# A conditioned transformer block on eight cores: the feed-forward gate is made behind the last projection and applied to the output, and ACT normalises one tile

## The chip, the cores and the metric

The kernel runs on the eight cores of one Trainium2 chip, one launch. The time is device microseconds of the slowest core. Each core works alone: TensorE (PE) multiplies matrices into PSUM, VectorE (DVE), ScalarE (ACT) and Pool (GpSimd) do the elementwise work, and SyncE (SP) issues every DMA.

## The reference

Four sequences of 512 tokens, 256 channels, 16 heads of 16 channels, in float32. `c` is one condition vector per sequence.

```python
ada = silu(c) @ w_ada + b_ada
sh_msa, sc_msa, g_msa, sh_mlp, sc_mlp, g_mlp = split(ada, 6)
h = ln(x, ln1_w, ln1_b) * (1 + sc_msa) + sh_msa
x = x + gamma1 * g_msa * attention(h)      # q, k, v scaled by gamma_qkv; softmax; projection
h = ln(x, ln2_w, ln2_b) * (1 + sc_mlp) + sh_mlp
mlp = gelu(h @ w_fc1 + b_fc1) @ w_fc2 + b_fc2
x = x + gamma2 * g_mlp * mlp
```

## The kernel before

Two cores share a sequence. Each takes all 512 tokens for keys and values and 256 of its own (two tiles of 128) for queries, output and feed-forward. Every engine has its own instruction stream, written by hand, and works through it in order; semaphores join the streams. The list ORDER, made by `attention_order`, sets the order of the middle part for all of them.

The start: SyncE loads x, the first blocks of w_ada (shift and scale of the first norm), the weights for the first q and k units (`wqk`), then everything else. After the norm, TensorE makes q and k units; units that need other partitions are spread by a placing product ("place") or by small DMAs into KP and QP (`rows_in_place[2]` and `rows_in_place[3]` for head groups 2 and 3).

Attention has 16 steps, four for each head group g. A step has scores (into banks ST, later also MX), exponentials on ACT, and the values product. The maxima for the softmax are 16 further products ("max", L464, two matmuls each into two of the four MX banks), numbered 0 to 15, four for each group. DVE reduces each (L863, `nm`). When a group's four are done, DVE splits them (`max_split`, `ms`), TensorE turns them ("max_turn", L519, into bank W) and DVE adds them into QP (L869), which the group's scores wait for. The table MAXIMA_BY says how many maxima have been issued by the end of each step. From step LATE_STEP on the scores alternate between the ST banks and MX[2], MX[3]; the first scores that use those MX banks wait until all 16 maxima are reduced:

```python
if u == 2 * LATE_STEP + 2:
    pe.wait_ge(maxed, G * QT * PAIRS)
```

At the end of each group ACT copies the values (`o_copy`, OS), TensorE turns them (`o_turn`, into W, L569) and DVE divides by the sums (`o_norm`, AQ). The turn of maxima of group g and the turn of outputs share bank W, so the former waits for `o_norm` of two groups before.

Both gates, g_msa and g_mlp, are one product of 512 columns (stage "gates", step 3, L372 into W); ACT copies it (L717), and Pool adds the bias, multiplies by gamma and folds the first gate into w_proj (`wpg`) and the second into w_fc2. For TensorE's full-precision products weights and activations are split into a high and a low part (`w2_high`, `w2_low`, `H2H`); Pool splits w_fc1 and six of the eight tiles of w_fc2, DVE the other two (`split_w2`, L772 to L776).

After the last projection DVE takes mean and variance of both tiles in MX[0] and MX[1], normalises both (L911), TensorE makes shift and scale of the second norm ("ada", L361) and four warm-up products (L378), turns the tiles, and ACT and DVE write `H2H` and `H2`. DVE makes the low halves of H2 (L926) and XB, which is the residual plus `gbias2` (L931, waits for `bias2_ready`). TensorE makes eight hidden tiles (L608; from the fifth on they reuse bank MX[2], and it first waits for w_fc2's splits and for XB), ACT applies gelu (L756), and the output product (L619) ends in MX[0] and MX[1], to which DVE adds XB (L941).

Of the kernel before, what the change touches and what calls it, by code (L numbers as in the profile page):

```python
# [59 lines left out]
def attention_order():  # L60
# [20 lines left out]
    for s in range(STEPS):  # L81
# [13 lines left out]
        if kt == 2 and g == G - 1:  # L95
# [4 lines left out]
              ("o_turn", G - 1), ("o_norm", G - 1), ("proj", 0), ("proj", 1), ("a_turn", 1), ("last_proj",), ("ada",)]  # L100
# [11 lines left out]
BESIDE = {0: (("take", KQ_LAST), ("v", 2)), 1: (("v", 3),), 3: (("gates",),)}  # L112
MAXIMA_BY = (7, 8, 8, 10, 11, 12, 12, 14, 15, 16)
# [33 lines left out]
def block_program(nc, x, cols, rows, w_qk, w_v, w_proj, w_fc1, w_fc2, w_ada, out):  # L147
    with ExitStack() as ctx:
# [6 lines left out]
        def sem(name):  # L155
            return ctx.enter_context(nc.semaphore(name))
# [37 lines left out]
        gates = sb("gates", [P, 2, C])  # L194
        gate1, gate2 = gates[:, 0, :], gates[:, 1, :]
# [28 lines left out]
        TURN2_BANKS = [(ST[0], ST[1]), (MX[2], O)]  # L224
        FC1_BANKS = [W, MX[3], ST[0], ST[1], MX[2], O]
# [12 lines left out]
        wfirst_in, wqk_in, wv_in = map(sem, ("wfirst_in", "wqk_in", "wv_in"))  # L238
# [16 lines left out]
        w1_split, w2_split, w2_rest_split = sem("w1_split"), sem("w2_split"), sem("w2_rest_split")  # L255
# [56 lines left out]
        def _(sp):  # L312
# [8 lines left out]
            for first, last, landed in ((0, K_MID, wfirst_in), (K_MID, UNITS, wqk_in)):  # L321
                sp.dma_start(wqk[:, :, first * P:last * P], qk[:, :, first * P:last * P]).then_inc(landed, 16)
# [33 lines left out]
        def _(pe):  # L356
# [62 lines left out]
            for stage, *a in ORDER:  # L419
                if stage == "project":  # L420
# [13 lines left out]
                    if u < HALVED:  # L434
                        pe.wait_ge(wfirst_in, 16)
# [58 lines left out]
                if stage == "gates":  # L494

                    pe.wait_ge(silu_ready, 2)
                    pe.wait_ge(ada_rest_in, 16)
                    pe.wait_ge(max_copied, 2)
# [137 lines left out]
            pe.wait_ge(w2_rest_split, FT - W2_BY_POOL)  # L636
# [14 lines left out]
        def _(act):  # L651
# [17 lines left out]
            load_table(ACT.Exp)  # L669
# [27 lines left out]
            for stage, *a in ORDER:  # L697
# [62 lines left out]
        def _(dve):  # L760
# [7 lines left out]

            def split_w2(m):
                dve.wait_ge(w2_in, 16)  # L770
                dve.wait_ge(bias2_ready, 1)
                link(dve.tensor_tensor(w2[:, m, :], w2[:, m, :], gate2[:, :], ALU.mult))  # L772
                dve.wait_ge(rows_in_place[2], 16 * 12)
                dve.wait_ge(rows_in_place[G - 1], 16 * 12)
                link(dve.tensor_copy(w2_high[:, m, :], w2[:, m, :]))
                dve.tensor_tensor(w2_low[:, m, :], w2[:, m, :], w2_high[:, m, :].bitcast(F32),  # L776
                                  ALU.subtract).then_inc(w2_rest_split, 1)
# [60 lines left out]
            for stage, *a in ORDER:  # L838
# [26 lines left out]
                if stage == "max_turn":  # L865
# [4 lines left out]
                    if g == G - 1:  # L870
                        split_w2(W2_BY_POOL)
# [10 lines left out]
                if stage == "o_norm":  # L882
# [10 lines left out]
                    if g == G - 2:  # L893
                        split_w2(FT - 1)
# [234 lines left out]
```

## Time and profile before

| | |
|---|---|
| time, median of 3 runs | 81.20 us (81.11 to 81.61) |
| the profiled execution | 81.12 us |
| its span on the slowest core (5) | 79.4 us |
| spans of cores 0 to 7 | 79.0, 78.6, 79.3, 79.1, 78.6, 79.4, 78.7, 79.0 us |
| mean granted clock of TensorE | 1.000 on seven cores, 0.998 on core 4 |
| busy, share of the span | PE 89%, DVE 66%, ACT 62%, Pool 60% |
| chain that ended last | PE 66%, DVE 9%, DMA 8%, ACT 8% |

The span runs from the first to the last instruction of a core; 1.7 us of the time lie outside it. The chain is the work followed back from the last instruction, at each step to what released it. A busy share counts work that lies beside other work too.

### The profile page before, as it was taken

The page shows a single profiled execution, that of the slowest core. Times are in us where ns is not written, and L with a number is a line of the kernel's source. Part 1 is how long each engine was busy: PE and PEld are TensorE (multiplying, and loading weights), DVE is VectorE, ACT ScalarE, POOL GpSimd, SP SyncE. Part 2 cuts the span into 40 slices and gives each one's busy share as a digit, 9 for nine tenths or more (in the row PEclk, how much of TensorE's full clock was granted, in tenths as well). Part 3 has the DMA queues.
Part 4 walks back from the last instruction along what each step waited for, and adds up shares of the span by engine and source line. Part 5 has one row for each costly group of instructions (what it writes and reads, how often), then busy time and mean ns, then how long its engine had stood idle before and what let it go on. Part 6 is the DMA issues. An engine that isn't in the chain of part 4 may idle for free.

```text
span 79.4 us, 1572 instructions; the slowest of 8 cores (78.6 to 79.4 us)
## 1 busy us (share of the span) xinstructions
PE 70.5 (89%) x520; PEld 51.4 (65%) x520; DVE 52.3 (66%) x113; ACT 49.3 (62%) x96; POOL 47.8 (60%) x96
## 2 busy tenths in 40 slices
PE   1999599999999898999988989899989979999960
PEld 1998496636967476544545454444359959999950
DVE  0358729748969899397777995979045897355240
ACT  5054748986953399556855575798690870999000
POOL 5988995299190007999999999999997000000000
DMA  0779999999999632212000000000000000000012
GB/s 8 139 173 198 282 304 361 311 298 260 315 356 336 181 105 70 83 50 90 17 0 0 4 0 0 8 0 0 0 0 0 0 0 0 8 0 0 0 48 84
DMA packets 5543, 8.12 MB, mean 102 GB/s; under 512 B 800, under 2 KB 4256, under 8 KB 5536
## 3 DMA queue, kind: packets, MB, share of 16 engines
q1 hardware_dynamic: 5536, 8.03, 34.2%
q8 instruction: 4, 0.07, 0.3%
q14 instruction: 3, 0.02, 0.1%
HBM read 6.59 MB, written 0.26 MB: 86 GB/s over the span
## 4 chain that ended last, share of the span: by engine, by line
PE 66%; DVE 9%; DMA 8%; ACT 8%; SPq 3%; issue 2%; ACTq 0%
DMA wada<-in_w_ada 8%; PE MX L619 7%; PE O L553 7%; PE ST L535 6%; PE W L446 4%; PE MX L464 4%; PE ST L436 3%; DVE nm L863 3%; ACT PB L727 3%; PE MX L608 3%; PE MX L367 3%; PE W L372 2%; PE W L519 2%; PE W L361 2%; PE O L436 2%
## 5 line engine op out<-in xcount | busy, mean ns | idle before, releaser
L863 DVE TENSOR_REDUCE nm<-MX 128x2 f32<-128x1024 f32 x16 | 18.9, 1219 | 2.5 <-PE MX L464 2.4
L535 PE MATMUL ST<-QP,KP 64*128 64x256 f32 x52 | 7.9, 324 | 1.3 <-DVE QP L869 0.6
L727 ACT ACTIVATE PB<-ST 128x512 f32<-128x512 f32 x14 | 7.6, 602 | 1.7 <-PE ST L535 1.5
L1009 POOL TENSOR_TENSOR w_low<-FULL,UH 128x256 fp32r<-128x256 f32 x5 | 3.6, 747 | 8.3 <-ACT FULL L688 8.3
L727 ACT ACTIVATE FULL<-ST 128x512 f32<-128x512 f32 x12 | 6.5, 595 | 3.3 <-PE ST L535 3.2
L535 PEld LDWEIGHTS ST<-QP,KP 64*128 64x128 f32 x52 | 5.1, 185 | 5.3 <-issue 2.9
L378 PE MATMUL W<-ident 128*128 128x128 f32 x34 | 6.5, 374 | 1.6 <-POOL ident L956 1.6
L378 PEld LDWEIGHTS W<-ident 128*128 128x128 f32 x34 | 6.3, 286 | 1.6 <-POOL ident L956 1.6
L464 PE MATMUL MX<-KP,QP 64*128 64x512 f32 x32 | 6.4, 428 | 0.1
L619 PE MATMUL MX<-w_high,UH 128*128 128x256 f32 x32 | 6.2, 282 | 0.0
L1027 POOL TENSOR_TENSOR w_low<-w,w_high 128x256 fp32r<-128x256 f32 x8 | 5.6, 725 | 0.2
L935 DVE TENSOR_TENSOR UH<-U,UH 128x256 fp32r<-128x256 f32 x8 | 3.4, 426 | 3.4 <-ACT U L756 3.4
L657 ACT ACT_TABLE_LOAD x4 | 5.1, 1283 | 0.1
L619 PEld LDWEIGHTS MX<-w_high,UH 128*128 128x128 f32 x32 | 5.1, 188 | 0.0
L1050 POOL TENSOR_TENSOR w<-w,gates 128x256 f32<-128x256 f32 x6 | 4.7, 790 | 0.0
L1052 POOL TENSOR_TENSOR w_low<-w,w_high 128x256 fp32r<-128x256 f32 x6 | 4.4, 738 | 0.5
L553 PE MATMUL O<-FULL,VA 128*32 128x256 f32 x64 | 4.5, 388 | 0.0
L619 PE MATMUL MX<-w_low,UH 128*128 128x256 f32 x16 | 4.5, 280 | 0.0
L802 DVE BATCH_NORM_STATS2 st<-X 128x6 f32<-128x256 f32 x4 | 1.7, 418 | 4.1 <-DMA X<-in_x 4.1
L553 PE MATMUL O<-PB,VA 128*32 128x256 f32 x64 | 4.3, 385 | 0.0
L1001 POOL TENSOR_TENSOR w_low<-wqk,w_high 128x128 fp32r<-128x128 f32 x6 | 2.6, 453 | 2.3 <-ACT w_high L675 2.3
L464 PEld LDWEIGHTS MX<-KP,QP 64*128 64x128 f32 x32 | 2.9, 184 | 1.7 <-DVE KP L848 0.8
(207 smaller groups left out, 180.8 us busy)
## 6 DMA issues: line engine op xcount, KB each, us to landing
wada<-in_w_ada SPq DMA_DIRECT2D x1, 1024.0 KB, 12.0
w<-in_w_fc SPq DMA_DIRECT2D x2, 512.0 KB, 14.3
w<-in_w_fc SPq DMA_DIRECT2D x1, 1024.0 KB, 18.1
RW<-in_rows SPq DMA_DIRECT2D x1, 896.0 KB, 14.1
X<-in_x SPq DMA_DIRECT2D x4, 128.0 KB, 3.6
wada<-in_w_ada SPq DMA_DIRECT2D x2, 256.0 KB, 5.7
wqk<-in_w_qk SPq DMA_DIRECT2D x1, 512.0 KB, 7.9
KP<-UH SPq DMA_DIRECT2D x8, 64.0 KB, 3.6
```

The costliest lines, as they stand in the source:

```text
L378: pe.matmul(bank[:, 0:P], ident[:, :], ident[:, :], start=True, stop=True)
L436: mm = pe.matmul(bank, wqk[:, k, u * P:(u + 1) * P], HT[:, k, 0:n], start=(k == 0), stop=(k == KT - 1))
L464: mm = pe.matmul(MX[2 * (n % 2) + e], q_rows(g, e, pair, HALF_ROWS)[:, t * P:(t + 1) * P], k_rows(g, e, pair, HALF_ROWS), start=True, stop ...
L535: mm = pe.matmul(bank, k_rows(g, e, pair, HALF_ROWS)[:, kt * P:(kt + 1) * P], q_rows(g, e, pair, HALF_ROWS), start=True, stop=True)
L553: mm = pe.matmul(O[VW * j:VW * (j + 1), 0:NQ], VA[:, kt, head_of(g, e, pair), :], probabilities(s)[:, PAIRS * e + pair, :], start=(kt == 0 ...
L619: mm = pe.matmul(MX[t][:, 0:C], UH[:, h, m, t * P:(t + 1) * P], (w2_high, w2_low)[w][:, m, :], start=(m == 0 and part == 0), stop=(m == FT ...
L657: act.activation(warm[:, :], ident[:, 0:1], function)
L727: act.activation(probabilities(s)[:, PAIRS * e:PAIRS * (e + 1), :].rearrange("p j n -> p (j n)"), score_bank(u)[:, :], ACT.Exp).then_inc(e ...
L863: dve.tensor_reduce(nm[:, g % 2, t, pair:GH:PAIRS], both, AX.X, ALU.max, negate=True).then_inc(maxed, 1)
L1027: ins = pool.tensor_tensor(w1_low[:, k, c:c + C], w1[:, k, c:c + C], w1_high[:, k, c:c + C].bitcast(F32), ALU.subtract)
L1050: link(pool.tensor_tensor(w2[:, m, :], w2[:, m, :], gate2[:, :], ALU.mult))
L1052: ins = pool.tensor_tensor(w2_low[:, m, :], w2[:, m, :], w2_high[:, m, :].bitcast(F32), ALU.subtract)
```

## The change

The gate product is cut in two. The half for the attention stays in step 3, 256 columns wide. The half for the feed-forward is made after the last projection and "ada", into MX[3]; ACT copies it, Pool adds bias and gamma, and DVE multiplies the output of the second product by it before it adds XB. w_fc2 is split as it comes from HBM, all eight tiles on Pool; DVE's two splits and all multiplications by the gate in w_fc2 are gone, and `gbias2` is made after the gate. ACT normalises the second of the two tiles in the second norm, with an offset `off` from DVE. The warm-ups there go from four to one. The gelu table is loaded after ACT has written H2, the exponential's table at "place" and no longer at the start. `wqk`'s first DMA is issued as two halves with a semaphore each. MAXIMA_BY issues the maxima up to one step earlier, and LATE_STEP goes from 10 to 8. Names of semaphores and tiles that follow from this are left out below.

```diff
-BESIDE = {0: (("take", KQ_LAST), ("v", 2)), 1: (("v", 3),), 3: (("gates",),)}
-MAXIMA_BY = (7, 8, 8, 10, 11, 12, 12, 14, 15, 16)
+BESIDE = {0: (("take", KQ_LAST), ("v", 2)), 1: (("v", 3),), 3: (("gate", 0),)}
+MAXIMA_BY = (7, 8, 9, 11, 12, 12, 14, 15, 16)
...
-LATE_STEP = 10
+LATE_STEP = 8
...
-WARM_INPUTS, WARM_NORM1, WARM_NORM2 = 16, 1, 4
+WARM_INPUTS, WARM_NORM1, WARM_NORM2 = 16, 1, 1
...
+        GATE_BANKS = (W, MX[3])
...
-            for first, last, landed in ((0, K_MID, wfirst_in), (K_MID, UNITS, wqk_in)):
+            for first, last, landed in ((0, 2, wfirst_in[0]), (2, K_MID, wfirst_in[1]), (K_MID, UNITS, wqk_in)):
...
-                    of_both = wada[:, :, :].rearrange("p k (s c) -> p k s c", c=C)[:, :, G_MSA:G_MLP + 1:G_MLP - G_MSA, :]
-                    products(W[:, :].rearrange("p (s c) -> p s c", s=2), lambda k: silu_wide[:, k, :],
-                             lambda k: of_both[:, k, :, :]).then_inc(gate_done, 1)
+                    m = a[0]
+                    if m == 0:
+                        pe.wait_ge(silu_ready, 2)
+                        pe.wait_ge(ada_rest_in, 16)
+                        pe.wait_ge(max_copied, 2)
+                    c0 = (G_MLP if m else G_MSA) * C
+                    products(GATE_BANKS[m][:, 0:C], lambda k: silu_wide[:, k, :],
+                             lambda k: wada[:, k, c0:c0 + C]).then_inc(gate_done, 1)
...
-            keep_warm(WARM_NORM2, MX[3])
+            keep_warm(WARM_NORM2, O)
             for t in range(QT):
-                pe.wait_ge(normed2, t + 1)
+                if t == 0:
+                    pe.wait_ge(normed2, 1)
+                else:
+                    pe.wait_ge(act_normed, 2)
...
+            pe.wait_ge(gate_raw, 2)
             keep_warm(WARM_TURNED, MX[3])
...
-            load_table(ACT.Exp)
...
                 if stage == "place":
+                    load_table(ACT.Exp)
...
             deviations(QT, 2)
-            load_table(ACT.Gelu_apprx_tanh)
+            act.wait_ge(scales_ready, 2)
+            act.activation(NRM[:, 1, :], MX[1][:, 0:C], ACT.Identity, bias=off[:, 1:2],
+                           scale=rs[:, 1:2]).then_inc(act_normed, 1)
+            act.wait_ge(gate_done, 2)
+            act.activation(gate2[:, :], GATE_BANKS[1][:, 0:C], ACT.Copy).then_inc(gate_raw, 1)
             act.wait_ge(affine, 2)
...
+            load_table(ACT.Gelu_apprx_tanh)
             for m in range(FT):
...
-                    if g == G - 1:
-                        split_w2(W2_BY_POOL)
...
-                    if g == G - 2:
-                        split_w2(FT - 1)
...
-            for t in range(QT):
-                dve.tensor_scalar(NRM[:, t, :], MX[t][:, 0:C], mv[:, t, 0:1], rs[:, t:t + 1],
-                                  ALU.subtract, ALU.mult).then_inc(normed2, 1)
+            dve.scalar_tensor_tensor(out=off[:, 1:2], in0=mv[:, 1, 0:1], scalar=-1.0, in1=rs[:, 1:2],
+                                     op0=ALU.mult, op1=ALU.mult).then_inc(scales_ready, 1)
+            dve.tensor_scalar(NRM[:, 0, :], MX[0][:, 0:C], mv[:, 0, 0:1], rs[:, 0:1],
+                              ALU.subtract, ALU.mult).then_inc(normed2, 1)
...
-                dve.tensor_tensor(Y[:, t, :], MX[t][:, 0:C], XB[:, t, :], ALU.add).then_inc(y_ready, 1)
+                link(dve.tensor_tensor(Y[:, t, :], MX[t][:, 0:C], gate2[:, :], ALU.mult))
+                dve.tensor_tensor(Y[:, t, :], Y[:, t, :], XB[:, t, :], ALU.add).then_inc(y_ready, 1)
...
-            for m in range(W2_BY_POOL):
-                link(pool.tensor_tensor(w2[:, m, :], w2[:, m, :], gate2[:, :], ALU.mult))
+            for m in range(FT):
                 link(pool.tensor_copy(w2_high[:, m, :], w2[:, m, :]))
                 ins = pool.tensor_tensor(w2_low[:, m, :], w2[:, m, :], w2_high[:, m, :].bitcast(F32), ALU.subtract)
             ins.then_inc(w2_split, 1)
+            pool.wait_ge(gate_raw, 2)
+            link(pool.tensor_tensor(gate2[:, :], gate2[:, :], RW[:, ROW_AMLP, :], ALU.add))
+            link(pool.tensor_tensor(gate2[:, :], gate2[:, :], RW[:, ROW_G2, :], ALU.mult))
+            pool.tensor_tensor(gbias2[:, :], gate2[:, :], RW[:, ROW_B2, :], ALU.mult).then_inc(bias2_ready, 1)
```

On TensorE, from the scores of step 2 to the maxima of step 4, there stood (L464 are maxima, L553 the values, L519 the turn of maxima, L372 the gate product):

```order
L535 MATMUL ST<-QP,KP 128x256 x4
L553 MATMUL O<-PB,VA 32x256 x8
L519 MATMUL W<-ident,ms 128x128 x4
L535 MATMUL ST<-QP,KP 128x256 x4
L464 MATMUL MX<-KP,QP 128x512 x4
L372 MATMUL W<-wada,silu_wide 128x512 x2
L535 MATMUL ST<-QP,KP 128x256 x4
L464 MATMUL MX<-KP,QP 128x512 x2
```

and there stands now:

```order
L536 MATMUL ST<-QP,KP 128x256 x4
L463 MATMUL MX<-KP,QP 128x512 x2
L554 MATMUL O<-PB,VA 32x256 x8
L520 MATMUL W<-ident,ms 128x128 x4
L536 MATMUL ST<-QP,KP 128x256 x4
L463 MATMUL MX<-KP,QP 128x512 x4
L371 MATMUL W<-wada,silu_wide 128x256 x2
L536 MATMUL ST<-QP,KP 128x256 x4
L463 MATMUL MX<-KP,QP 128x512 x2
```

One maximum (two matmuls) has moved ahead of the values and the turn, and the gate product is half as wide.

On TensorE, from the scores of step 6 to step 9, there stood:

```order
L535 MATMUL ST<-QP,KP 128x256 x4
L553 MATMUL O<-PB,VA 32x256 x8
L519 MATMUL W<-ident,ms 128x128 x4
L535 MATMUL ST<-QP,KP 128x256 x4
L464 MATMUL MX<-KP,QP 128x512 x4
L535 MATMUL ST<-QP,KP 128x256 x4
L464 MATMUL MX<-KP,QP 128x512 x2
L553 MATMUL O<-FULL,VA 32x256 x8
L535 MATMUL ST<-QP,KP 128x256 x4
L464 MATMUL MX<-KP,QP 128x512 x2
```

and there stands now:

```order
L536 MATMUL ST<-QP,KP 128x256 x4
L463 MATMUL MX<-KP,QP 128x512 x2
L554 MATMUL O<-PB,VA 32x256 x8
L520 MATMUL W<-ident,ms 128x128 x4
L463 MATMUL MX<-KP,QP 128x512 x2
L536 MATMUL ST<-QP,KP 128x256 x4
L463 MATMUL MX<-KP,QP 128x512 x2
L536 MATMUL ST<-QP,KP 128x256 x4
L463 MATMUL MX<-KP,QP 128x512 x2
L554 MATMUL O<-FULL,VA 32x256 x8
L536 MATMUL MX<-QP,KP 128x256 x4
```

The four maxima of group 3 have moved: the first stands before the values and the turn of group 2's maxima, the last before the values of steps 6 and 7; the scores of step 9 (the last row) now go to the MX banks, the turn of outputs follows them.

On ACT, from the square root's small activation to the first gelu, there stood (`warm` and ACT_TABLE_LOAD are a table load, H2H and HT are H2):

```order
L657 ACTIVATE warm<-ident 128x1
L741 ACTIVATE AT<-MX,vb,PC 128x128
L661 ACTIVATE dev<-mv,eps 128x2
L657 ACT_TABLE_LOAD
L657 ACTIVATE warm<-ident 128x1
L749 ACTIVATE H2H<-ST,LAB 128x128
L749 ACTIVATE H2H<-MX,LAB 128x128
L749 ACTIVATE HT<-ST,LAB 128x128
L749 ACTIVATE HT<-MX,LAB 128x128
L756 ACTIVATE UH<-W,PC 128x256
```

and there stands now:

```order
L661 ACTIVATE warm<-ident 128x1
L745 ACTIVATE AT<-MX,vb,PC 128x128
L665 ACTIVATE dev<-mv,eps 128x2
L749 ACTIVATE NRM<-MX,off,rs 128x256
L752 ACTIVATE gate<-MX 128x256
L757 ACTIVATE H2H<-ST,LAB 128x128
L757 ACTIVATE H2H<-MX,LAB 128x128
L757 ACTIVATE HT<-ST,LAB 128x128
L757 ACTIVATE HT<-MX,LAB 128x128
L661 ACT_TABLE_LOAD
L661 ACTIVATE warm<-ident 128x1
L765 ACTIVATE UH<-W,PC 128x256
```

The gelu table's load has moved behind the four H2 rows, and one normalisation and the copy of the second gate have come in ahead of them.

## Rows read from the trace of the kernel before

**Rows 1.** Chain of waits, core 5: start us, us, what.
```profile
3.60 6.35 DMA wada<-in_w_ada
...
12.29 1.10 PE W L436 x4
...
34.41 1.93 PE W L372 x4
...
36.77 0.23 PE MX L464 x2
...
38.77 1.24 DVE nm L863
...
62.43 0.95 PE MX L378 x8
...
76.82 0.42 DVE AQ L941
```

**Rows 2.** Timeline, core 0, first projection: start, us, engine, line [idle before].
```profile
11.95 0.45 PE L436 MATMUL W<-HT,wqk 128*128 128x256 f32 x1 [0.61 <-DMA wqk<-in_w_qk]
```

**Rows 3.** Timeline, core 5, ACT: placing of rows, table load, first gelu.
```profile
24.91 0.69 ACT L708 ACTIVATE KP<-ST,spare 128x512 fp32r<-128x512 f32 x1 [2.02 <-PE ST L416]
...
61.83 1.28 ACT L657 ACT_TABLE_LOAD   x1
...
63.12 0.20 ACT L657 ACTIVATE warm<-ident 128x1 f32<-128x1 f32 x1
...
67.50 0.47 ACT L756 ACTIVATE UH<-W,PC 128x256 fp32r<-128x256 f32 x1 [1.88 <-PE W L608]
```

**Rows 4.** Timeline, core 5, attention steps 2 to 10.
```profile
33.55 0.69 DVE L869 TENSOR_TENSOR QP<-QP,W 128x512 fp32r<-128x512 f32 x1 [1.20 <-PE W L519]
...
36.37 0.60 ACT L717 ACTIVATE gates<-W 128x512 f32<-128x512 f32 x1 [1.31 <-PE W L372]
...
41.51 0.63 PE L519 MATMUL W<-ident,ms 128*128 128x128 f32 x4 [0.35 <-DVE AQ L891]
...
42.85 4.81 DVE L863 TENSOR_REDUCE nm<-MX 128x2 f32<-128x1024 f32 x4
...
45.65 0.51 PE L535 MATMUL ST<-QP,KP 64*128 64x256 f32 x4
...
46.25 1.09 ACT L727 ACTIVATE PB<-ST 128x512 f32<-128x512 f32 x2
...
47.81 1.07 PE L553 MATMUL O<-PB,VA 128*32 128x256 f32 x16
...
49.05 0.63 PE L519 MATMUL W<-ident,ms 128*128 128x128 f32 x4 [0.16 <-DVE AQ L891]
```

**Rows 5.** Timeline, core 5, SyncE: last placing transfers of group 3.
```profile
35.81 1.20 SPq L340 DMA_DIRECT2D QP<-w_low  x2
```

**Rows 6.** Instructions of tile QP: its DMAs' time to landing.
```profile
DMA to landing us min/median/max: 2.0/2.2/4.3
```

**Rows 7.** Timeline, core 5, second norm.
```profile
62.63 0.99 DVE L911 TENSOR_SCALAR NRM<-MX,mv,rs 128x256 f32<-128x256 f32 x2
...
63.92 0.16 DVE L786 TENSOR_TENSOR LAB<-scaled_wb,rest 128x4 f32<-128x4 f32 x1
...
64.12 0.46 ACT L749 ACTIVATE H2H<-ST,LAB 128x128 fp32r<-128x128 f32 x1 [0.79 <-PE O L597]
```

**Rows 8.** Timeline, core 5: Pool beside DVE, H2's low halves, TensorE behind them.
```profile
50.22 0.73 POOL L1052 TENSOR_TENSOR w_low<-w,w_high 128x256 fp32r<-128x256 f32 x1
...
50.32 0.91 DVE L772 TENSOR_TENSOR w<-w,gates 128x256 f32<-128x256 f32 x1
...
65.72 0.76 DVE L926 TENSOR_TENSOR H2H<-HT,H2H 128x256 fp32r<-128x256 f32 x2 [0.24 <-ACT HT L749]
...
66.94 0.31 PEld L608 LDWEIGHTS W<-H2H,w_high 128*128 128x128 f32 x2
...
68.02 0.40 PE L608 MATMUL MX<-H2H,w_high 128*128 128x256 f32 x2
```

More of the change, by code:

```diff
@@ L99, in attention_order @@
     order += [("values", STEPS - 2), ("base", 0), ("values", STEPS - 1), ("o_copy", G - 1), ("base", 1),
-              ("o_turn", G - 1), ("o_norm", G - 1), ("proj", 0), ("proj", 1), ("a_turn", 1), ("last_proj",), ("ada",)]
+              ("o_turn", G - 1), ("o_norm", G - 1), ("proj", 0), ("proj", 1), ("a_turn", 1), ("last_proj",), ("ada",), ("gate", 1)]
     return order
@@ L111 @@
            ("place_rows",), ("max_turn", 0), 1)
-BESIDE = {0: (("take", KQ_LAST), ("v", 2)), 1: (("v", 3),), 3: (("gates",),)}
-MAXIMA_BY = (7, 8, 8, 10, 11, 12, 12, 14, 15, 16)
+BESIDE = {0: (("take", KQ_LAST), ("v", 2)), 1: (("v", 3),), 3: (("gate", 0),)}
+MAXIMA_BY = (7, 8, 9, 11, 12, 12, 14, 15, 16)
 ORDER = attention_order()
-LATE_STEP = 10
-WARM_INPUTS, WARM_NORM1, WARM_NORM2 = 16, 1, 4
+LATE_STEP = 8
+WARM_INPUTS, WARM_NORM1, WARM_NORM2 = 16, 1, 1
 WARM_TURNED = 2
-W2_BY_POOL = 6
 SAME = 64
@@ L193, in block_program @@
         AQ, AT = sb("AQ", [P, QT, C]), sb("AT", [P, KT, NQ])
-        gates = sb("gates", [P, 2, C])
-        gate1, gate2 = gates[:, 0, :], gates[:, 1, :]
+        gate1, gate2 = sb("gate1", [P, C]), sb("gate2", [P, C])
         gbias1, gbias2 = sb("gbias1", [P, C]), sb("gbias2", [P, C])
@@ L237, in block_program @@
         ada_rest_in = sem("ada_rest_in")
-        wfirst_in, wqk_in, wv_in = map(sem, ("wfirst_in", "wqk_in", "wv_in"))
+        wfirst_in = [sem("w_of_slot_0_in"), sem("w_of_slot_1_in")]
+        wqk_in, wv_in = map(sem, ("wqk_in", "wv_in"))
         wp_in, w1_in, w2_in = map(sem, ("wp_in", "w1_in", "w2_in"))
@@ L254, in block_program @@
         weighted1, biased = sem("weighted1"), sem("biased")
-        w1_split, w2_split, w2_rest_split = sem("w1_split"), sem("w2_split"), sem("w2_rest_split")
+        w1_split, w2_split = sem("w1_split"), sem("w2_split")
         weights_high, weights_low = [sem("w_qk_high"), sem("w_v_high")], sem("weights_low")
@@ L434, in _ @@
                     if u < HALVED:
-                        pe.wait_ge(wfirst_in, 16)
+                        pe.wait_ge(wfirst_in[u // 2], 16)
                         mm = pe.matmul(bank, wqk[:, k, u * P:(u + 1) * P], HT[:, k, 0:n],
@@ L493, in _ @@
                     values_of(t)
[L494 to L498, printed above, removed]
-                    of_both = wada[:, :, :].rearrange("p k (s c) -> p k s c", c=C)[:, :, G_MSA:G_MLP + 1:G_MLP - G_MSA, :]
-                    products(W[:, :].rearrange("p (s c) -> p s c", s=2), lambda k: silu_wide[:, k, :],
-                             lambda k: of_both[:, k, :, :]).then_inc(gate_done, 1)
+                if stage == "gate":
+                    m = a[0]
[6 more added lines that the diff above has]
+                             lambda k: wada[:, k, c0:c0 + C]).then_inc(gate_done, 1)
                 if stage == "ada":
@@ L635, in _ @@
             pe.wait_ge(w2_split, 1)
-            pe.wait_ge(w2_rest_split, FT - W2_BY_POOL)
             pe.wait_ge(x1_biased, QT)
@@ L714, in _ @@
                     copy_values(a[0])
-                if stage == "gates":
+                if stage == "gate" and a[0] == 0:
                     act.wait_ge(gate_done, 1)
-                    act.activation(gates[:, :, :].rearrange("p s c -> p (s c)"), W[:, :], ACT.Copy).then_inc(gate_raw, 1)
+                    act.activation(gate1[:, :], W[:, 0:C], ACT.Copy).then_inc(gate_raw, 1)
                 if stage == "scores":
@@ L767, in link @@
                 dve.wait_ge(dve_step, steps[0])
[L769 to L777, printed above, removed]
             def add_shift(m, columns):
@@ L1042, in _ @@
             ins.then_inc(biased, 1)
-            link(pool.tensor_tensor(gate2[:, :], gate2[:, :], RW[:, ROW_AMLP, :], ALU.add))
-            link(pool.tensor_tensor(gate2[:, :], gate2[:, :], RW[:, ROW_G2, :], ALU.mult))
             pool.wait_ge(w2_in, 16)
-            pool.tensor_tensor(gbias2[:, :], gate2[:, :], RW[:, ROW_B2, :], ALU.mult).then_inc(bias2_ready, 1)
             pool.wait_ge(rows_in_place[2], 16 * 12)
             pool.wait_ge(rows_in_place[G - 1], 16 * 12)
-            for m in range(W2_BY_POOL):
-                link(pool.tensor_tensor(w2[:, m, :], w2[:, m, :], gate2[:, :], ALU.mult))
+            for m in range(FT):
                 link(pool.tensor_copy(w2_high[:, m, :], w2[:, m, :]))
```

## Prediction

> **What bounds the kernel now.** I read the spans of the cores first: core 5 is the slowest with 79.4 us, and the page and the rows below are its own. Then the chain of waits [rows 1], to see which engine each stretch waits for. Its first long piece is the transfer of a block of w_ada, which lands at 3.60 + 6.35 = 9.95 us; from the first projection at 12.29 on it is TensorE nearly all the way, broken by VectorE in the attention steps (a maximum reduction of 1.24 at 38.77) and in the second norm, and closed by one VectorE addition of 0.42 at 76.82. The timeline of the attention steps [rows 4] shows the two places where TensorE stands for VectorE: 0.35 at 41.51 and 0.16 at 49.05, each time ahead of a turn of maxima. The profiled execution took 81.12 us, 0.08 under the median of 81.20; I sum against it and add 0.08 at the end. A measurement of this kernel can tell a change from none at about 1%, 0.81 us.
>
> **The change part by part.**
>
> **Start.** wqk's first DMA becomes two. Core 5 starts its projection behind the w_ada block, not behind wqk, so nothing moves there; core 0 waits 0.61 for wqk [rows 2], but with a span of 79.0 it has 0.4 to spare before it is the slowest. SyncE gets one more issue, about 0.6 by half of the pair in [rows 5], ahead of all later loads; the first to feel it are the splits of the w_qkv remainders behind the first projections. I take 0, bounds -0.2 and +0.3, half of that issue. The exponential's table load goes from the start to the placing of rows. ACT idles 2.02 there before 24.91, and a load and the one-column activation behind it are 1.28 and 0.20 [rows 3]: covered, 0, with 0.5 to spare; without cover up to 1.5 on TensorE's way.
>
> **Attention.** The gate product on TensorE falls from 512 to 256 columns: the wide one holds the chain for 1.93 at 34.41, and four 256-column pieces took 1.10 at 12.29 [rows 1]; half of the wide one is 0.97. I take 0.9 saved. One pair of maximum matmuls (number 8) moves ahead of it, into step 2: +0.23 by the pair at 36.77. So the scores of step 4 come 0.67 earlier. ACT's copy of the gate shrinks from 0.60 [rows 4] to the 0.47 of a 256-column activation [rows 3], another 0.13, since the exponentials follow it at once: -0.80. On DVE the reduction of maximum 8 (1.24) falls into its 1.20 of idleness before the addition at 33.55 [rows 4], so group 2 is reduced one reduction earlier. At the turn of maxima of step 6 TensorE carries maximum 12 as well (+0.23) and sheds its 0.35 of waiting: 0.80 - 0.23 + 0.35 = 0.92 earlier, 40.6 instead of 41.51. Behind it DVE has three reductions instead of four: from 42.85 - 0.92 = 41.93, three times 1.20 (4.81 over four) end at 45.55.
>
> There the new wait stands: with LATE_STEP 8 the scores of step 9, not of step 11, wait for all sixteen reductions. Queued behind them on TensorE are the turn of group 1's outputs, the scores of step 10 and the values of 8 and 9; ACT's exponentials of step 9 wait for them. They start at 45.6 against 45.65: the whole 0.9 is used up at this point. It returns, since before TensorE got there early and then waited for the same reductions at its next turn. DVE's tail (last reduction 47.66, turn at 49.05) is now two microseconds earlier, and TensorE's own chain counts: scores at 45.6, exponentials 0.60 later for 1.09 [rows 4], so 47.3, half of a values pair of 1.07, so 47.85, turn at 47.9 against 49.05. From there both orders are alike. I take **-1.1**; the bounds are -1.45 (0.97 and both waits, 0.35 and 0.16) and -0.4 (0.9 less two pairs of 0.23: nothing of DVE's gain gets through).
>
> The two waits for rows placed by DMA (maxima 8 and 12) come earlier too. Group 3's last transfer is issued at 35.81 + 0.60 = 36.4 and takes 2.2 in the median [rows 5, 6], so 38.6; TensorE is at maximum 12 at about 39.3 (40.6 less a values pair of 1.07 and its own 0.23): cover 0.7.
>
> **w_fc2.** Pool splits eight tiles without multiplying, at most 0.73 for each of two operations. Even from 50.22, where it was at the first tile before [rows 8], that is 11.7 us, done by 62, needed at 68. DVE loses two splits that no chain piece rests on: 0.
>
> **Second norm.** DVE loses one of two normalisations (half of 0.99) and gets a small operation like the 0.16 of [rows 7]: its scales for the hidden layer are ready at 64.08 - 0.33 = 63.75. ACT normalises tile 1 from 62.8 and copies gate2, twice 0.47 to 0.60: 63.75 to 64.0. TensorE makes the second gate half and one warm-up where four warm-ups took 0.95 [rows 1]: 0.97 to 1.10 and 0.24, so the transposes start 0.25 to 0.4 later, but the second pair no longer waits for DVE. ACT's first H2H stood at 64.12; I take 63.9: **-0.2**, bounds -0.35 and +0.2. The gelu table, loaded behind H2 now, needs 1.28 and 0.20 out of an idle 1.88 [rows 3]: 0, with 0.4 to spare.
>
> **The gate's vector work** now begins only here, at 63.8, when gate2 is copied: three linked Pool operations of 0.73 [rows 8], about 0.8 apart, to 66.2. Behind them wait DVE's two XB additions and, behind those, TensorE's fifth hidden tile at 68.02: the additions take 0.8, so there is 0.8 to spare. But DVE's low halves of H2 (0.76 for two at 65.72, some 0.2 earlier now) meet the second and third of them. What such a meeting costs is seen at 50.32: DVE's product of two SBUF tensors took 0.91, from start to 0.28 behind the end of Pool's operation (50.22 + 0.73 = 50.95). So a low half begun at 65.5 ends at 66.2 + 0.28 = 66.5 and the next at 66.9, where TensorE wants both at 66.94 - 0.2 = 66.74: **+0.2**, bounds 0 and +0.4. The Trainium skill ("SBUF — State Buffer", section "SBUF: two separate sides") says the same against this change: a VectorE instruction with two SBUF inputs and a GpSimd instruction that reads SBUF take turns, whole instruction by whole instruction. By that page alone the XB additions, which read PSUM and one SBUF tensor, would not be held; the sum would stay as it is.
>
> **Output.** After the last matmul DVE multiplies (0.42, like the row at 76.82 [rows 1]) and then adds; the last tile's DMA waits for both: **+0.45**, bounds 0.4 and 0.55, nothing beside it.
>
> Sum: -1.1 - 0.2 + 0.2 + 0.45 = -0.65, 81.12 - 0.65 = 80.47, and with the 0.08 about **80.5 us**.
>
> **The rivals.** *TensorE alone sets the attention* (30%): the reductions are done before step 9 and the low halves meet nothing: -1.45 - 0.3 + 0.4, about 79.9. For it: DVE has idle 1.20 to put to use. Against: three reductions behind the turn fill DVE without a gap up to the new wait. *The new wait bites* (10%): the reduction of maximum 12, now ahead of the QP addition on DVE, keeps that addition where it was. Three reductions then end at 42.85 + 3.6 = 46.45, the scores of step 9 start 0.8 late, the turn gains 0.3: +0.15, about 81.3. *Rows land late* (5%), the slower side: transfers into QP took up to 4.3 [rows 6]; from 36.4 that is 40.7, TensorE stops 1.4 at maximum 12 with the values of 4 and 5 and the turn queued behind it: about 81.9. From a landing at 39.95 on the kernel is slower than before; the median lands 1.3 earlier. *Table loads show* (3%): if ACT stood still for as long again behind each load, the placing would come 2.76 - 2.02 = 0.7 late and the first gelu 0.9, most of which the hidden tiles cover: with 0.3 for it about 81.5. The row at 61.83 ends at 63.11 and its activation follows at once [rows 3], against it. The Trainium skill ("ScalarE: Activation LUTs", section "What ACT_TABLE_LOAD costs") adds a drain of about 1.38 us to each switch; the trace shows none here.
>
> **How the numbers follow.** The forecast holds 48%, from 80.1 to 80.9 (its likeliest part); the rivals 30, 10, 5 and 3; 4% is for a loss that I name nowhere. Faster by over 1% (under 80.39): the first rival and a quarter of the forecast, 0.42. Slower by over 1% (over 82.0): half of the late rows and the unnamed, 0.07. The rest, 0.51, lies within 1%. Range: 79.8 to 81.4, which takes in the bounds of the unknown costs up to the new wait's rival and leaves out the late rows, the table loads, the unnamed and the low edge of the first rival.
>
> **What would show it.** The gate product at 34 takes about 1.0; the turn of step 6 starts near 40.6 without a wait for DVE; the scores of step 9 wait about half a microsecond for a reduction; the turn of step 10 starts near 47.9; DVE's first low half of H2 lasts longer than 0.42 with a Pool operation beside it; two linked DVE operations close the kernel. It would be wrong if another core's transfers set the slowest start, if maximum 12 waits for a DMA, or if XB is late for the fifth tile.

## The result, and the profile after

The changed kernel takes 82.73 us in the median (82.38 to 83.29) against 81.22 in the same measurement: a ratio of 1.020 with the interval 1.014 to 1.026. It is slower by 1.5 us; 80.5 was forecast and the range ended at 81.4. In each of its four executions one to four of the eight cores had a mean granted clock of only 0.975 to 0.979. (The ratios here compare executions in the faster of two states, the medians take in all.)

Seven cores of the profiled execution, which took 83.29 us, are about where they were; one is 2 to 3 us longer, and its clock is lower:

```profile
core 0: 79.1 us, clock 1.000
core 1: 79.7 us, clock 0.996
...
core 4: 78.5 us, clock 1.000
...
core 7: 81.6 us, clock 0.975
```

The chain of waits of core 7 (start, us, what) holds something that no row of before has: SyncE issues placing transfers one behind the other from 19.97 on, and the last one into QP lands 4.31 after its issue, with TensorE behind it.

```profile
19.97 1.23 SPq L339
...
28.88 4.31 DMA QP<-w_low
33.19 0.04 issue
33.23 0.80 PE MX L463 x2
34.03 1.86 PE O L554 x16
```

The timeline of the same core (start, us, engine, line, idle before) shows what stands there, and the other places that the prediction spoke of:

```profile
33.23 0.80 PE L463 MATMUL MX<-KP,QP 64*128 64x512 f32 x2 [2.18 <-DMA QP<-w_low]
33.96 1.93 PE L554 MATMUL O<-PB,VA 128*32 128x256 f32 x16
...
35.82 0.97 PE L520 MATMUL W<-ident,ms 128*128 128x128 f32 x4
...
37.66 1.10 PE L371 MATMUL W<-wada,silu_wide 128*128 128x256 f32 x4
...
38.80 0.39 ACT L721 ACTIVATE gate<-W 128x256 f32<-128x256 f32 x1 [0.46 <-PE W L371]
...
43.76 0.66 PE L520 MATMUL W<-ident,ms 128*128 128x128 f32 x4
...
48.69 0.51 PE L536 MATMUL MX<-QP,KP 64*128 64x256 f32 x4 [0.64 <-DVE nm L862]
...
50.96 0.66 PE L520 MATMUL W<-ident,ms 128*128 128x128 f32 x4
...
65.72 0.46 ACT L757 ACTIVATE H2H<-ST,LAB 128x128 fp32r<-128x128 f32 x1
...
67.33 1.31 DVE L922 TENSOR_TENSOR H2H<-HT,H2H 128x256 fp32r<-128x256 f32 x2
67.40 0.95 POOL L1050 TENSOR_TENSOR gbias<-gate,RW 128x256 f32<-128x256 f32 x1
...
78.54 0.42 DVE L937 TENSOR_TENSOR AQ<-MX,gate 128x256 f32<-128x256 f32 x1
79.00 0.43 DVE L938 TENSOR_TENSOR AQ<-AQ,XB 128x256 f32<-128x256 f32 x1
```

The first row is maximum 8, which the change moved ahead of the values of steps 0 and 1. TensorE stands 2.18 us for group 2's rows, which SyncE places by DMA. Behind it the values pair takes 1.93 where [rows 4] had 1.07, and the turn 0.97 for 0.66 further down. The windows of the core say why (busy time of each engine, then PEclk, the granted clock): 0.50 is the lower of its two levels, 1.2 instead of 2.4 GHz.

```profile
32.00:34.00 2.00, 0.77 (x6) 0.33 (x9) 0.00 (x0) 0.07 (x1) 1.91 (x5) 0.77 0.32 94
34.00:36.00 2.00, 2.00 (x19) 0.73 (x18) 1.22 (x1) 0.00 (x0) 2.00 (x5) 0.50 0.22 68
36.00:38.00 2.00, 2.00 (x14) 1.42 (x15) 1.17 (x2) 0.74 (x2) 1.92 (x6) 0.87 0.22 66
38.00:40.00 2.00, 2.00 (x22) 1.17 (x24) 2.00 (x3) 1.44 (x4) 2.00 (x4) 1.00 0.00 0
```

Five other cores wait for the same transfers (1.18 us on core 0, 1.71 on core 1, 0.24 to 0.49 on three), without the fall. Core 4 shows no such idle row, yet starts maximum 8 as its rows land (0.04 us behind them); core 2 alone is in time there, and waits 0.39 at maximum 12 instead. The stages between fixed points of the chain (us; the columns of the experiments e5 and e9 are explained below; all but the third are medians over the eight cores):

| from, to | before | after | after, core 7 | e5 | e9 |
|---|---|---|---|---|---|
| first projection, turn of step 2 | 20.56 | 21.62 | 24.43 | 20.79 | 20.79 |
| turn of step 2, of step 6 | 8.67 | 7.63 | 7.94 | 7.73 | 7.40 |
| turn of step 6, of step 10 | 7.54 | 7.20 | 7.20 | 7.20 | 7.42 |
| turn of step 10, first hidden tile | 16.02 | 15.75 | 15.75 | 15.75 | 15.72 |
| first hidden tile, last product | 11.71 | 11.80 | 11.79 | 11.79 | 11.79 |
| last product, last addition | 0.46 | 0.92 | 0.93 | 0.91 | 0.92 |

The loss that was not forecast stands in the first row; on core 7 another 0.3 of it is in the second (7.94 where a core that did not wait takes 7.62). The others are shorter or longer as forecast.

### The profile page after: what moved, and what is told of

Its sections match the earlier page's. It is cut to its first block, busy times and chain, and to the rows that moved or that the text cites. A ratio compares the mean times of both kernels' runs of the same rounds, so it can differ in the third digit from the quotient of the medians.

```text
span 81.6 us, 1560 instructions; the slowest of 8 cores (78.4 to 81.6 us)
## 1 busy us (share of the span) xinstructions
PE 70.3 (86%) x518; PEld 51.4 (63%) x518; DVE 50.8 (62%) x109; ACT 50.1 (61%) x98; POOL 45.8 (56%) x94
## 4 chain that ended last, share of the span: by engine, by line
PE 58%; SPq 13%; DMA 11%; DVE 7%; ACT 4%; issue 3%; ACTq 0%
SPq L339 10%; PE O L554 9%; PE MX L624 7%; DMA wada<-in_w_ada 6%; DMA QP<-w_low 5%; DVE nm L862 4%; PE ST L536 4%; PE ST L435 3%; PE MX L463 3%; PE MX L613 3%; PE W L520 3%; PE MX L366 2%; PE W L613 2%; PE W L360 2%; PE O L435 2%
## 5 line engine op out<-in xcount | busy, mean ns | idle before, releaser
L463 PE MATMUL MX<-KP,QP 64*128 64x512 f32 x32 | 7.3, 458 | 2.3 <-DMA QP<-w_low 2.2
L536 PE MATMUL ST<-QP,KP 64*128 64x256 f32 x48 | 6.9, 320 | 1.5 <-ACT FULL L731 0.6
L731 ACT ACTIVATE PB<-ST 128x512 f32<-128x512 f32 x12 | 6.6, 603 | 1.7 <-PE ST L536 1.5
L536 PEld LDWEIGHTS ST<-QP,KP 64*128 64x128 f32 x48 | 4.6, 185 | 4.2 <-DVE QP L868 2.0
L1048 POOL TENSOR_TENSOR gate<-gate,RW 128x256 f32<-128x256 f32 x1 | 0.7, 726 | 10.8 <-ACT gate L752 10.8
L1045 POOL TENSOR_TENSOR w_low<-w,w_high 128x256 fp32r<-128x256 f32 x8 | 5.8, 730 | 0.6
L1024 POOL TENSOR_TENSOR w_low<-w,w_high 128x256 fp32r<-128x256 f32 x8 | 5.6, 732 | 0.2
L884 DVE RECIPROCAL rden<-W 128x8 f32<-128x8 f32 x4 | 0.8, 205 | 7.1 <-PE W L570 7.1
L554 PE MATMUL O<-PB,VA 128*32 128x256 f32 x64 | 5.2, 449 | 0.0
L998 POOL TENSOR_TENSOR w_low<-wqk,w_high 128x128 fp32r<-128x128 f32 x6 | 3.6, 630 | 1.5 <-ACT w_high L678 1.5
## 6 DMA issues: line engine op xcount, KB each, us to landing
w<-in_w_fc SPq DMA_DIRECT2D x1, 1024.0 KB, 19.1
```

The lines of the kernel that those rows point to most:

```text
L463: mm = pe.matmul(MX[2 * (n % 2) + e], q_rows(g, e, pair, HALF_ROWS)[:, t * P:(t + 1) * P], k_rows(g, e, pair, HALF_ROWS), start=True, stop ...
L536: mm = pe.matmul(bank, k_rows(g, e, pair, HALF_ROWS)[:, kt * P:(kt + 1) * P], q_rows(g, e, pair, HALF_ROWS), start=True, stop=True)
L554: mm = pe.matmul(O[VW * j:VW * (j + 1), 0:NQ], VA[:, kt, head_of(g, e, pair), :], probabilities(s)[:, PAIRS * e + pair, :], start=(kt == 0 ...
L731: act.activation(probabilities(s)[:, PAIRS * e:PAIRS * (e + 1), :].rearrange("p j n -> p (j n)"), score_bank(u)[:, :], ACT.Exp).then_inc(e ...
L1024: ins = pool.tensor_tensor(w1_low[:, k, c:c + C], w1[:, k, c:c + C], w1_high[:, k, c:c + C].bitcast(F32), ALU.subtract)
```

## The experiments

Theory A: TensorE stands at the early maximum 8 for rows that land late, and the clock that falls behind the standing makes it dear. Theory B: the loss is at the end of the kernel or in the new wait of step 9. Theory C: the split of the wqk transfer delays the loads behind it. The runs below were made on three chips (e1 to e4 on one, e5 to e8 on another, e9 to e11 on a third), each time beside the kernel before, which had medians of 82.1, 82.0 and 81.8 us there and single executions from 81.2 to 84.8.

**e1: maximum 8 back.**

```diff
-MAXIMA_BY = (7, 8, 9, 11, 12, 12, 14, 15, 16)
+MAXIMA_BY = (7, 8, 8, 11, 12, 12, 14, 15, 16)
```

> The changed kernel with maximum 8 back in step 3: it stands behind the turn of group 1's maxima again, so it meets the rows of group 2 two microseconds later. Theory A (the loss is TensorE standing at the early maximum 8 for group 2's rows, and the fall of its granted clock that follows it): no wait for a DMA at maximum 8 on any core, granted clock 0.99 or more on all cores, 80.3 to 81.2 us. Theory B (the loss is in the second norm, the gate's vector work and the output, or in the new wait of step 9): the time stays at 82.2 to 83.2. Theory C (the third wqk transfer disturbs the loads behind it): 82 or more as well, with late landings of the first weights.

82.01 us median (81.11 to 83.20), ratio 0.994 (0.983 to 1.005). No core waits at maximum 8, as A has it, and two executions are at 81.11 and 81.42; only the first lies in A's range. With maximum 8 back, maxima 10 and 11 wait for DVE instead (0.1 and 0.4), and the stretch from the first projection to the turn of step 10 takes 36.5, where before took 36.77. In the profiled execution core 3 waits 0.68 at maximum 12 for group 3's rows, its clock falls (0.979) and it is 2 us longer than the rest: the second of the two waits is close as well.

**e2: the kernel before with maximum 8 moved.**

```diff
-MAXIMA_BY = (7, 8, 8, 10, 11, 12, 12, 14, 15, 16)
+MAXIMA_BY = (7, 8, 9, 10, 11, 12, 12, 14, 15, 16)
```

> The kernel before with maximum 8 alone moved into step 2, nothing else of the change. Theory A: waits for a DMA of 0.3 to 2 us at maximum 8 on several cores, a granted clock under 0.99 on at least one, 82.0 to 83.5 us. Theories B and C: 80.9 to 81.6, as before.

85.51 us median (82.87 to 87.43) against 82.09: one number in a table does the damage by itself, and more than expected. In the profiled execution five of the eight cores wait at maximum 8 (0.19 to 2.48), and the clock falls on two of them. The timeline of core 4 (clock 0.980, span 83.4):

```profile
33.82 0.49 PE L464 MATMUL MX<-KP,QP 64*128 64x512 f32 x2 [2.48 <-DMA QP<-w_low]
```

Cores that did not wait had spans of 80.6 to 80.9 too, over a microsecond more than in the profile before. The table leaves maximum 10 where it was. On core 6, whose row shows no wait at maximum 8, DVE idles 1.59 ahead of maximum 10's reduction, and TensorE then waits 0.68 and 0.76 for DVE at the turns of steps 6 and 10, where [rows 4] had 0.35 and 0.16. So e2's time is not maximum 8's wait alone.

**e3: w_fc2's load behind all placing transfers.**

```diff
-            sp.dma_start(w2[:, :, :], w_fc2.rearrange("(k p) n -> p k n", p=P)).then_inc(w2_in, 16)
...
                 move(half, Q_HALVES, QP[:, last, :], KQ_LAST, P // 2, P, 2, NQ, rows_in_place[G - 1])
+            sp.dma_start(w2[:, :, :], w_fc2.rearrange("(k p) n -> p k n", p=P)).then_inc(w2_in, 16)
```

> The changed kernel with the load of w_fc2 issued behind all placing transfers instead of ahead of them; the order on TensorE stays. Theory A1 (group 2's rows are late because the small transfers stand in the queue behind w_fc2's megabyte): the last transfer of group 2 takes 2 to 2.5 us instead of 4.3, the wait at maximum 8 falls under 0.5 us on all cores, 80.2 to 81.2 us. Theory A2 (they are late because SyncE issues twelve of them one after the other, about 0.6 us each): the landings stay where they are, waits of 0.3 to 2 us, 82 or more. Theory B: 82 or more without the waits.

81.52 us median (80.29 to 84.51), ratio 0.984 (0.973 to 0.995); 80.29 and 80.54 in the two executions in which every core kept its clock. No core waits at maximum 8. The view of a tile gives the time from issue to landing of group 2's last four transfers, out of the low halves (32 or 64 KB each). Before, on core 5:

```profile
DMA to landing us min/median/max: 2.5/2.8/3.1
```

After, on core 7:

```profile
DMA to landing us min/median/max: 2.6/3.3/4.3
```

And in e3, on core 0:

```profile
DMA to landing us min/median/max: 2.0/2.1/2.3
```

The last of the four takes 2.0 on every core here, 2.5 to 4.8 after and 2.0 to 3.9 before. So A1 holds for group 2: the small transfers stood behind w_fc2's megabyte, issued at 9 to 11 and on its way for 18 to 20 us. Core 6 is the exception (clock 0.959, span 82.8), and two things happen to it: its clock is already low between 11 and 15 us (0.60 and 0.55 in two stretches of 2 us), so that the placing starts 1.3 to 2 us later than elsewhere; then maximum 12 waits 1.11 for a transfer of group 3 that took 4.1, and the clock falls again (0.53 from 42 to 44). What held that transfer is not shown: w_fc2's load is now issued right behind it, but e5 has a late one without.

**e4: warm-up products ahead of maximum 8.**

```diff
+                    if n == QT * PAIRS * 2:
+                        keep_warm(WARM_ROWS, MX[2 * (n % 2)])
+                    if g >= 2:
+                        pe.wait_ge(rows_in_place[g], 16 * 12)
```

> The changed kernel with eight warm-up products of 128 columns (0.24 us each at full clock, 1.9 together) ahead of maximum 8, so that TensorE works while group 2's rows are on the way. If the standing itself is the whole price: still 82.3 or more, since the core that waits longest starts maximum 8 no earlier and the others 1 to 1.9 later. If the price of the slowest core is mainly the clock that falls behind the standing: granted clock 0.99 or more on all cores, spans within 1 us of each other, 81.0 to 82.0 us. Theory B: 84 or more, the warm-ups come on top.

83.40 us median (82.37 to 86.94), ratio 1.011 (0.999 to 1.022). In the profiled execution all clocks are 0.996 or more and the spans within 1 us (80.1 to 81.1), though core 6 still waits 0.76. The products behind are at full speed (core 1):

```profile
31.81 2.05 PE L378 MATMUL MX<-ident 128*128 128x128 f32 x16
33.79 0.51 PE L466 MATMUL MX<-KP,QP 64*128 64x512 f32 x2
34.22 1.07 PE L557 MATMUL O<-PB,VA 128*32 128x256 f32 x16
```

The two executions that kept the clock took 82.37 and 82.86, 0.4 to 0.9 more than expected, because the 2.05 us come on top on every core; by the time alone the first reading of the expectation (82.3 or more) would stand as well. Two of the four executions had a core at 0.96 to 0.98 without a trace of where; so this one alone doesn't prove the part of the clock.

**e5: w_fc2's load when group 3's rows have landed** (e3's place, and a wait ahead of it).

```diff
+            sp.wait_ge(rows_in_place[G - 1], 16 * 12)
+            sp.dma_start(w2[:, :, :], w_fc2.rearrange("(k p) n -> p k n", p=P)).then_inc(w2_in, 16)
```

> The changed kernel with w_fc2's load issued only when group 3's rows have landed, so that the megabyte stands neither ahead of group 2's nor behind or beside group 3's small transfers. Theory A: group 2's last transfers take 2.0 to 2.3 us, group 3's too, no wait for a DMA over 0.5 us at maximum 8 or 12 on any core, spans of 77.7 to 78.8 us, 80.3 us (80.0 to 80.8), which is what the prediction gave for the rest of the change. Theory B: over 81.5.

81.38 us median (80.42 to 83.87), ratio 0.987 (0.980 to 0.994). No wait at maximum 8; spans 77.7 to 78.5 on seven cores. Core 7 waited 0.79 at maximum 12 (one of its transfers took 3.7) and had 79.2 at full clock. Four more cores start maximum 12 just as their last row lands (0.04 to 0.05 behind it), three of them 0.35 to 0.45 late, which the idle rows hardly show. Three of the four executions are over the 80.8 expected at most. So A holds for group 2, and group 3's rows stay a risk in this order. The 3.7 is not w_fc2's doing, since its load is issued behind that landing; what it is stays open.

**e6: wqk's first transfer whole** (the two halves of the diff joined again).

> The changed kernel with the first wqk transfer in one piece again, so that every later load is issued one issue (about 0.6 us) earlier. Theory C (the split delays w_fc2's load, and with it group 2's rows): the waits at maximum 8 shrink by 0.6 us or more, most cores wait under 0.5, 81.0 to 81.8 us. Theory A without C: the waits stay at 0.3 to 2.2 us, 82.0 to 83.3 us.

83.99 us median (83.35 to 86.63) against 81.99. Waits of 0.27 to 1.32 at maximum 8 on four cores, and 1.33 at maximum 12 on core 2, whose clock fell to 0.50 behind it. The waits are shorter than after (2.18 at most there), but they remain and the time is no better; and in e2, which has no split, the rows of group 2 land 19.1 to 22.0 us behind the first projection, as late as after (19.0 to 21.8). So the split is not what makes the loss; that it adds a few tenths is not excluded.

**e7: e5 with the tables of before.**

```diff
-MAXIMA_BY = (7, 8, 9, 11, 12, 12, 14, 15, 16)
+MAXIMA_BY = (7, 8, 8, 10, 11, 12, 12, 14, 15, 16)
-LATE_STEP = 8
+LATE_STEP = 10
```

> The same kernel as the one with w_fc2's load behind group 3's rows, with the table of maxima and LATE_STEP of the kernel before; the halved gate product and the changes at the end stay. It prices the tables when the rows are in time. By the prediction the halved product and the smaller copy are worth 1.0, and the second norm, the low halves and the output cost 0.45 together: 80.5 to 80.9 us against 80.3 with the new tables. If the tables are what the attention gains by, 80.9 to 81.4.

80.85 us median (80.52 to 81.31), ratio 0.989 (0.984 to 0.995), every core at 0.99 or more in all four executions. The stretch from the first projection to the turn of step 10 takes 36.23 (before 36.77, e5 on cores that do not wait 35.6): the halved gate product and copy give 0.5 with the old tables, the new tables another 0.6.

**e8: e5 with a stand that is no transfer** (the first line is Pool's, in the split of w_fc1, the last TensorE's, ahead of the maxima of groups 2 and 3).

```diff
+                    if k == 0 and c == 0:
+                        ins.then_inc(stand, 1)
...
                         pe.wait_ge(rows_in_place[g], 16 * 12)
+                        pe.wait_ge(stand, 1)
```

> The same kernel as the one with w_fc2's load behind group 3's rows, with a wait put ahead of maximum 8 until Pool has made the first low part of w_fc1, near 33.6 us: TensorE stands about 2.2 us on every core, for a reason that is no transfer. If standing there is what lets the granted clock fall: several cores under 0.99, the product of values behind the stand at 1.5 to 1.9 us instead of 1.07, 82.5 to 85 us. If the fall belongs to late transfers alone: 0.99 or more on all cores, equal spans of 79.5 to 80.5, 81.2 to 82.3 us.

85.57 us median (85.31 to 86.08), ratio 1.048 (1.042 to 1.053): slower still than expected. The clock falls on every core, in all four executions; the view of the cores, and core 2's timeline:

```profile
core 0: 82.8 us, clock 0.975
...
core 2: 84.0 us, clock 0.959
core 3: 82.4 us, clock 0.979
```

```profile
34.17 0.79 PE L466 MATMUL MX<-KP,QP 64*128 64x512 f32 x2 [2.70 <-issue]
34.89 1.93 PE L557 MATMUL O<-PB,VA 128*32 128x256 f32 x16
36.76 1.12 PE L523 MATMUL W<-ident,ms 128*128 128x128 f32 x4
```

The stand moves the turn of step 6 by 5.1 us against e5 (24.90 + 8.73 for 20.79 + 7.73, medians). Maximum 8 starts 3.0 later (22.3 behind the first projection for 19.3): the row's 2.70 count from the end of the scores, while without a wait TensorE starts maximum 8 0.3 before that end. The other 2.1 to 2.2 is the clock. No late transfer is needed for it.

**e11: the same with a shorter stand** (the wait is for an earlier Pool operation).

> The same as the run with a stand of 2.7 us ahead of maximum 8 on every core, with the wait ended by an earlier Pool operation, near 32.5 us, for a stand of about 1.2 us. If any stand there lets the clock fall: clocks of 0.96 to 0.98 on all cores again and 83 us or more. If it takes one of about 2 us, as the cores of the changed kernel suggest (those that stood 1.2 to 1.7 kept 0.99, the one that stood 2.2 fell): 0.99 or more on nearly all cores, spans of 79.0 to 79.8 and 81.0 to 81.8 us.

84.71 us median (83.58 to 84.82), ratio 1.029 (1.020 to 1.039). The expectation failed: TensorE stands 1.53 to 1.54 on every core, and in the profiled execution the clock falls on all eight:

```profile
core 0: 83.1 us, clock 0.959
core 1: 81.3 us, clock 0.977
...
core 4: 81.5 us, clock 0.979
```

In the other three executions six, seven and five of the eight cores were at 0.959 to 0.979, the rest at 0.996 or more. In e5, which is the same kernel without the stand, it was two cores of 32.

**e9: e5 with group 3's maxima and LATE_STEP as before, maximum 8 early.**

```diff
-MAXIMA_BY = (7, 8, 9, 11, 12, 12, 14, 15, 16)
+MAXIMA_BY = (7, 8, 9, 11, 12, 12, 12, 14, 15, 16)
-LATE_STEP = 8
+LATE_STEP = 10
```

> w_fc2's load behind group 3's rows, maximum 8 early as in the change, and the maxima of group 3 and LATE_STEP as in the kernel before, so that both groups' rows have time to spare. From the two runs it is made of: the stretch from the first projection to the turn of step 10 is 20.8 + 7.6 + 7.6 = 36.0 us, between the 35.7 with the new tables and the 36.2 with the old. Theory A: no wait for a DMA at maximum 8 or 12, no core under 0.99 in any run, 80.5 us (80.2 to 80.9), all runs within 0.6 of each other. If the early maximum 8 is what lets the clock fall even with the load moved: single runs of 82 to 84, as with the new tables.

80.13 us median (79.95 to 82.31), ratio 0.979 (0.975 to 0.984): the fastest of all, 2.1% under the kernel before. No core waits for a row. Four executions lie between 79.95 and 80.25; in the other two, 81.76 and 82.31, core 4 has a clock of 0.98, so that the expected spread of 0.6 did not hold. The profiled one shows it to be another place: core 4 waits 1.67 for a block of w_ada at the start, 1.75 follows for a product that took 1.06 on core 7 after, and the first projection comes 2.5 late (14.54 for 11.2 to 12.2).

```profile
10.00 1.08 PE L361 MATMUL O<-silu_same,wada 128*128 128x64 f32 x8 [1.67 <-DMA wada<-in_w_ada]
10.91 1.75 PE L361 MATMUL ST<-silu_same,wada 128*128 128x64 f32 x8
```

Of the other execution there is no trace.

**e10: the kernel before with w_fc2's load moved.** (The edit of e5.)

> The kernel before with w_fc2's load behind group 3's rows and nothing else. It tells how much of the gain of the runs with that load is the load's own. Theory A (the load's place matters only where maxima wait for rows, and in the kernel before they don't): 81.2 to 81.8, within 0.5% of the kernel before. If the load takes something away from other stages as well: 80.5 to 81.0.

81.50 us median (81.14 to 84.69), ratio 0.996 (0.992 to 1.000). The load's place gives little by itself; most of what e9 gains is the change's.

## Why the prediction was wrong

**The step that failed** is the sentence on the two waits for placed rows. It says that maxima 8 and 12 both come earlier, and then prices maximum 12 alone, with the median landing of [rows 6]. Maximum 8 got no landing and no cover; in the sum it was only the pair of matmuls at +0.23. Its rows were the ones that take long, since they are placed while w_fc2 is still coming in: of [rows 6], 2.2 is the median of all transfers into QP and 4.3 belongs to such a one. The trace of before had the numbers. On core 6 the last transfer of group 2 was issued at 28.2 and took 3.9, so the rows were there at 32.1, while the values of steps 0 and 1, ahead of which maximum 8 now stands, began at 31.2: no cover at all. The two issues, the time from the second to its landing, and the values, all of core 6:

```profile
27.60 1.22 SPq L340 DMA_DIRECT2D QP<-w_low  x2
...
DMA to landing us min/median/max: 3.9/3.9/3.9
...
31.20 1.07 PE L553 MATMUL O<-PB,VA 128*32 128x256 f32 x16
```

Cores 3 and 4 had no cover either (31.6 for 31.5, 31.5 for 31.1). On core 5, whose rows I read, 28.1 + 2.8 = 30.9 left 0.9 to 31.85. The cover of 0.7 for maximum 12 was too much as well: group 3's rows, forecast for 38.6, landed at 39.98 on core 2 and 39.46 on core 6 after, and maximum 12 started behind them, which was one of the signs of being wrong that the prediction named. A wait that comes earlier was judged on one core and by a median, where the slowest core and the slowest of twelve transfers decide.

**What it cost.** Core 7 is 3.96 behind a core of e5 that does not wait: 3.64 up to the turn of step 2 and 0.32 to that of step 6. Of this, 2.5 is the later start of maximum 8 (21.84 behind the first projection for 19.3; 2.18 of it shows as idle, the rest is overlap with the scores that the wait takes away), and 1.5 the lower clock behind it: from the start of maximum 8 to the turn of step 6 core 7 takes 10.53, core 0, which stood 1.18 and kept its clock, 9.06. The prediction had no term for the clock. That the clock can fall behind a stand, whatever TensorE waits for, is shown by e8 and e11; that the early maximum 8 makes the stand by e1, e2 and e3.

**The rivals.** Late rows were there as one, at 5% and at maximum 12. The mechanism was the right one at the wrong maximum, and its price, 1.4 for the standing, left the clock out. At maximum 12 it is real too (0.39 on core 2 after, 0.79 in e5, 1.11 in e3, 1.33 in e6). The new wait of step 9 (0.64 on core 7) did what the forecast gave it; the table loads cost nothing that shows.

**The terms that held.** Attention was put at -1.1: in e5, on the cores where rows are in time, the stretch is 35.6 against 36.77, -1.15. The gate product takes 1.10 for 1.93 and its copy 0.39 for 0.60 [rows 1, 4]; the turn of step 6 waits for no DVE. The second norm was -0.2 and is -0.27 (16.02 to 15.75). The output was +0.45 and is +0.46. The start is 0 within the spread of the cores (first projection at 11.9 in the median before and in e5, 11.5 after). The low halves of H2 were +0.2 and the stage grew by 0.09: the two took 1.31 instead of the 0.76 of [rows 8], with 0.95 for Pool's operation beside them. Only the second was held (0.97; the first took 0.43 as before), behind Pool's third operation, where the prediction had both held; it ended 0.29 behind that operation, for the 0.28 forecast. This agrees with the turn-taking that the prediction cited from the Trainium skill ("SBUF — State Buffer", section "SBUF: two separate sides"). TensorE shows no wait for them. The terms as measured sum to -0.87 where -0.65 was forecast, and e3 and e5 ran at 80.3 to 81.0 when every core kept its clock, around the 80.5 forecast, though on chips on which the kernel before was up to 0.9 slower than in the forecast's measurement; by their ratios (0.984 and 0.987, forecast 0.991) they gain somewhat more, with w_fc2's load moved besides.

**What was not foreseen in the tables.** The early maxima of group 3 and LATE_STEP 8 are worth nothing: between the turns of steps 2 and 10 it is 7.62 + 7.20 = 14.82 in e5 on a core that doesn't wait and 7.40 + 7.42 = 14.82 in e9. With maximum 12's pair ahead of it the turn of step 6 comes 0.22 later, and the turn of step 10 follows it 0.22 sooner; and maximum 12 comes close to its rows. The 0.6 that the tables give (e7, 36.23) is there in e9 too (35.62), so it comes from group 2's maxima alone.

On why w_fc2's load holds up transfers that are issued 17 us later the Trainium skill ("DMA: Bandwidth & Descriptors", section "Queues, rings and completion order") says: what one engine issues goes into one ring on each of the DMA engines, which take descriptors in the order of the ring. The landings of e3 and e5 against those after agree (group 2's last transfer 2.0 on every core, for 2.5 to 4.8). This order is not all: a transfer of group 3 took 4.0 on core 3 of e1, issued when w_fc2's load had landed there, and one took 3.7 in e5, ahead of that load's issue.

## What to carry to other kernels

Before an instruction is moved ahead of others, list every semaphore that it waits on, and for each one that a DMA raises set its latest landing over all cores, not the median, against the new start. Small transfers on which TensorE waits should not be issued behind a large load that nobody needs yet: make the large load wait for them. Price a stand of TensorE at more than its own length, since the products behind it may run at half clock.

## What the runs showed of the hardware

- Behind a stand of 1.53 us in the middle of a busy stretch the granted clock went down to 0.50 on all eight cores of e11's profiled execution and on 18 of the 24 in its other three by their mean clocks, behind one of 2.70 on all 32 of e8. The same was seen behind 0.68 (e1, core 3), 1.11 (e3, core 6) and 1.39 (e2, core 2), but not behind 0.79 (e5, core 7), 1.32 (e6, core 4) and 1.71 (after, core 1). What tells these apart stays open; the length of the stand alone doesn't.
- Beyond the stand itself, the lower clock cost 1.5 us (after, core 7: 2.18 standing) to 2.7 (e11, median over the cores: 1.54 standing). This is the time from the start of maximum 8 to the turn of step 6, 10.5 and 11.8, over the 9.1 of cores that kept the clock; in e8 it is 11.3.
- Transfers of 32 KB between parts of SBUF, the last of group 2, land in 2.0 us on all cores of e3 and e5 and in 2.5 to 4.8 (after) behind a megabyte from HBM. The last of group 3 take 2.0 to 3.7 in e5 with no such load issued yet; what holds these stays open.
- Between two fixed points of the chain where nothing waits for a transfer, cores agree within 0.07 us (turn of step 2 to turn of step 6: 8.63 to 8.70 on the 16 cores of before and e10). The first projection, which waits for transfers, starts at 11.4 to 12.4 on the same cores.
